# The late table products of a two-layer graph network, each made in four parts behind four gathers

### What does this kernel compute?

```python
xt = jnp.einsum('ni,rio->rno', x, weight)      # 8 relations
messages = xt[edge_type, col]
out = jax.ops.segment_sum(messages, row, num_segments=num_nodes)
x = _layernorm(x + jax.nn.relu(out + bias))
```

### Which lines change?

Each of the 64 products from `TABLED` on is made in four pieces of 256 columns, two for each relation, one behind each of four totals in a row, where it was one product of two matmuls of 512 columns behind one total. The fourth piece signals that the product is done, and ScalarE's eviction moves to that item, three items later than before; it still reads all 512 columns in one instruction. The transpose moves from the fourth to the fifth of every 24 items. The 132 earlier products stay as they are.

```diff
--- before.py
+++ after.py
@@ -58,7 +58,7 @@
 FIRST, BEHIND, TABLED = 4 * EARLY + 36, 2, 4 * EARLY + 112
 TABLE_PACE = 6
 assert T * P >= E and T % 4 == 0 and P < COLS <= 2 * P and BLOCKS > 8
-assert FIRST < TABLED < 4 * W and TABLED % 4 == 0 and 4 * TABLE_PACE > 4
+assert FIRST < TABLED < 4 * W and TABLED % 4 == 0 and TABLE_PACE > 5
 QUAD = 4
 PAIR_T = T // 2
 PAIRS = PAIR_T + W - 1
@@ -379,13 +379,19 @@
         def block_of(i):
             return min((i + W - 1) // BT, BLOCKS - 1)
 
+        PIECES = 2 * KC
+
+        def piece_at(i):
+            n, k = TABLED + i // TABLE_PACE, i % TABLE_PACE
+            return (n, k) if k < PIECES and n < 4 * W else None
+
         def product_at(i):
-            n = TABLED + i // TABLE_PACE
-            return n if i % TABLE_PACE == 0 and n < 4 * W else None
+            n, k = piece_at(i) or (None, None)
+            return n if k == PIECES - 1 else None
 
         def turn_at(i):
             w = TABLED // 4 + i // (4 * TABLE_PACE) + 1
-            return w if i % (4 * TABLE_PACE) == TABLE_PACE // 2 and w < W else None
+            return w if i % (4 * TABLE_PACE) == PIECES and w < W else None
 
         def tiles_for(b):
             if b == 0:
@@ -461,16 +467,23 @@
 
         def product(e, n):
             w, half, q = n // 4, n // 2 % 2, n % 2
-            if n >= TABLED:
-                e.wait_ge(s_xe, n)
-                e.wait_ge(s_xtc, min((n + 3) // 4 + 1, W))
-            elif n >= XT_BANKS:
+            if n >= XT_BANKS:
                 e.wait_ge(s_xe, n - XT_BANKS + 1)
             for k in range(KC):
                 ins = e.matmul(pb[:, xt_bank(n), :], x_t[:, w % 2, k, :],
                                w0[:, k, half * 4 + q * 2:half * 4 + q * 2 + 2, :],
                                start=(k == 0), stop=(k == KC - 1))
             ins.then_inc(s_xm, 1)
+
+        def piece(e, n, m):
+            w, (r, k) = n // 4, divmod(m, KC)
+            if m == 0:
+                e.wait_ge(s_xe, n)
+                e.wait_ge(s_xtc, min((n + 3) // 4 + 1, W))
+            ins = e.matmul(pb[:, TURN_AT, r * D:(r + 1) * D], x_t[:, w % 2, k, :], w0[:, k, n % 4 * 2 + r, :],
+                           start=(k == 0), stop=(k == KC - 1))
+            if m == PIECES - 1:
+                ins.then_inc(s_xm, 1)
 
         def keep_product(e, n):
             half = n // 2
@@ -1062,8 +1075,8 @@
                 total(i)
                 if turn_at(i) is not None:
                     turn_x(e, turn_at(i))
-                if product_at(i) is not None:
-                    product(e, product_at(i))
+                if piece_at(i) is not None:
+                    piece(e, *piece_at(i))
                 if i == T + 5 * PACE:
                     e.wait_ge(s_xe, 4 * W)
                     e.wait_ge(s_wq, 48)
```

### Where does the old version spend its time?

One profiled execution on the slowest core, in us unless ns is written; L12 is line 12 of the kernel. 1 busy time (PEld: TensorE's weight loads), 2 busy tenths in 40 slices (PEclk: granted clock), 3 DMA queues, 4 the chain that ended last, 5 costly groups with the idle time before them and its releaser, 6 DMA issues. The chain is left out here.

```text
span 5130.3 us, 87375 instructions
## 1 busy us (share of the span) xinstructions
PE 4302.3 (84%) x20011; PEld 2917.6 (57%) x20011; DVE 4553.0 (89%) x14060; ACT 2875.0 (56%) x7582; POOL 3175.0 (62%) x3328
## 2 busy tenths in 40 slices
PE   8887777777777777656999999999999999998998
PEld 3444444333333334444577777777777777776666
DVE  5889889999999999666689999999999999998656
ACT  4875545555555555201467777777777777773222
POOL 2036667777777777777467777777777777770000
PEclk9999999999999999878999999999999999999999
DMA  6244444333333333434767777777777777773000
GB/s 201 103 133 131 129 123 127 103 102 103 104 103 100 104 101 105 132 105 141 236 198 216 215 215 215 215 216 216 216 216 216 215 215 216 215 215 106 7 11 32
DMA packets 312395, 779.05 MB, mean 152 GB/s; under 512 B 75107, under 2 KB 131681, under 8 KB 311889
## 3 DMA queue, kind: packets, MB, share of 16 engines
q0 software_dynamic: 212592, 654.04, 44.1%
q1 hardware_dynamic: 95665, 116.48, 7.1%
q10 hardware_dynamic: 3632, 2.88, 0.2%
HBM read 691.52 MB, written 81.59 MB: 151 GB/s over the span
## 5 line engine op out<-in xcount | busy, mean ns | idle before, releaser
L848 POOL DMA_INDIRECT big<-xt_table,big x1617 | 1542.0, 954 | 856.9 <-issue 451.9
L1848 POOL DMA_INDIRECT big<-kv_table,walk_s x1664 | 1579.2, 949 | 534.9 <-issue 467.0
L883 ACT ACTIVATE walk_s<-walk_s,big 128x128 f16<-128x128 f16 x3136 | 1050.7, 394 | 619.0 <-DVE walk_s L1197 615.5
L1053 PE MATMUL pb<-big,walk_s 128*128 128x256 f32 x3234 | 1069.0, 426 | 229.9 <-DMA big<-xt_table,big 128.9
L1887 PE MATMUL pb<-big,early 128*128 128x264 f32 x3328 | 835.1, 394 | 101.4 <-issue 83.5
L1275 DVE TENSOR_TENSOR node_a<-node_a,pb 128x256 f32 (+1 forms) x1617 | 662.8, 410 | 208.1 <-PE pb L1053 193.4
L1871 PE MATMUL pb<-node_a,late 128*128 x3328 | 811.1, 387 | 1.2 <-issue 0.7
L1053 PEld LDWEIGHTS pb<-big,walk_s 128*128 128x128 f32 x3234 | 549.9, 207 | 386.1 <-DMA big<-xt_table,big 175.4
L963 PE MATMUL pb<-walk_s 128*128 128x256 f16 x1568 | 442.6, 287 | 349.0 <-ACT walk_s L883 301.2
L1887 PEld LDWEIGHTS pb<-big,early 128*128 128x128 f32 x3328 | 597.0, 190 | 222.8 <-issue 123.5
L1871 PEld LDWEIGHTS pb<-node_a,late 128*128 128x128 f32 x3328 | 601.4, 191 | 66.3 <-issue 1.8
(11 more groups left out here) (312 smaller groups left out, 5638.7 us busy)
## 6 DMA issues: line engine op xcount, KB each, us to landing
xt_table<-big SPq DMA_DIRECT2D x98, 512.0 KB
big<-kv_table,walk_s POOLq DMA_INDIRECT x1664
big<-xt_table,big POOLq DMA_INDIRECT x1617
late<-pen_table SPq DMA_DIRECT2D x832, 12.1 KB
kv_table<-big SPq DMA_DIRECT2D x49, 256.0 KB, 4.0
x_store<-big SPq DMA_DIRECT2D x49, 128.0 KB, 3.7
big<-x_store SPq DMA_DIRECT2D x6, 1024.0 KB, 8.0
out<-big SPq DMA_DIRECT2D x48, 128.0 KB
```

Of the source, the lines that this page charges most:

```text
L848: e.indirect_dma_start(sum_rows[:, q % SUM_ROWS, k, :], None, rows_of, bass.IndirectOffsetOnAxis(ap=idx_all[:, i:i + 1], axis=0))\
L883: ins = e.activation(hot_v[:, t % SORT_HOTS, v, :], hot_q[:, t % SORT_HOTS, :], ACT.Copy, scale=part_c[:, t:t + 1])
L1053: e.matmul(pb[:, bank, 0:D], one_hot, sum_rows[:, q % SUM_ROWS, k, :], start=True, stop=True)\
L1848: e.indirect_dma_start(rows[:, q % ROW_RING, k, 0:2 * D], None, kv_table, bass.IndirectOffsetOnAxis(ap=src_i[:, i:i + 1], axis=0))\
```

### How fast was the old version?

| | us |
|---|---|
| median of 3 runs | 5127.76 |
| lowest and highest | 5126.65, 5127.80 |
| the profiled execution | 5132.14 |
| its span, first to last instruction | 5130.3 |
| VectorE busy | 4553.0 (89%) |
| TensorE busy | 4302.3 (84%) |
| ScalarE busy | 2875.0 (56%) |
| GpSimd busy | 3175.0 (62%) |

### What was predicted before the run?

VectorE's pace, broken by waits for TensorE's totals, bounds the stretch. Waits of 48.6 us, less 2.9 that stay, 3 for transposes and 6 at block changes, gave 37 us gained: 5095 us profiled, 5091 median; range 5078 to 5112.

### Did it help?

The kernel now needs 0.59% less time.

The changed kernel takes 5098.08 us (5093.68 to 5101.42, 4 runs) against 5127.78 us: 0.9941 of the time before, 95% interval 0.9924 to 0.9958. It gains 29.7 us where 37 were forecast, inside the range. A second set of five runs, beside nine of the kernel before on the same chip, gave 0.9946 (0.9933 to 0.9960). The profiled execution took 5095.9 us.

What follows compares the result with a forecast made beforehand.

Steps and rivals of the forecast that it cites:

- What bounds the stretch: First 379 gather items, with the 64 late products: VectorE is fullest but waits 48.6 us for TensorE's totals.
- The split: Late products on TensorE: four pieces of 0.43 us hold it as long as one product, 1.72 us; added matmuls cost nothing.
- The rival of exposed weight loads: Pieces on TensorE: at 0.81 us each TensorE becomes the bound, 31 us lost, 5159 us; chance 0.07.
- What the last piece leaves on the path: ScalarE's eviction stands behind one piece: gap between totals falls to 2.52 us, 1.25 late, so VectorE does not wait.
- the 0.83 us to spare: Ordinary round: the total is 1.25 us late and VectorE absorbs 2.08, leaving this margin.
- The transposes: 15 transposes right behind the last piece: 2.08 us late, just what VectorE absorbs; 0.2 us each, 3 us of waits.
- The changes of block: Three in the stretch, where VectorE's items are short and TensorE has more to do: 6 us of waits left.
- the 2.9 that stay in any case: VectorE's waits for totals in the stretch, in us, that stay without any product.
- The waits that move: First piece's waits for the earlier eviction and copied transpose, product stores, x tile loads and POOL's gathers: cost nothing.
- given back later: Behind the stretch: POOL is slower, the last gather hardly moves; 0 to 8 us gained, 5120 to 5128 us; chance 0.11.
- The rival that TensorE stays too full: In the stretch TensorE needs 96% of VectorE's time, waits half kept; 16 us gained, 5112 us; chance 0.14.

Runs made afterwards that it cites:

- the later eviction alone: The kernel before, products in one piece, with the eviction of a late product one item later in ScalarE's order: 5080.7 us, 0.9915 of before.

### Why was the prediction right, and where it was off?

*What bounds the stretch* was right: VectorE's pace, broken by waits for totals. Over the kernels that keep all of the work the time follows those waits: 48.6, 34.9, 24.7, 15.3 and 11.2 us at ratios of 1, 0.9964, 0.9946, 0.9938 and 0.9915. The other four, with 6.4 to 8.0 us, lie at 0.9900 to 0.9912, too close together to be put in order.

*The split* was right. A piece holds TensorE for 646.51 - 646.08 = 0.43 us, from its own start to that of the sort right behind it, against 0.43 taken, and its weight loads of 190 ns stay under the streaming. The rival of exposed weight loads fell. By the rule of the Trainium skill, "TensorE: Matmul & The Clock Gate", section "What overlaps and what doesn't", loads of the whole array would not overlap a matmul in flight; the trace decides against it here, with the piece's 0.43 us beside the load's 0.19.

*What the last piece leaves on the path* was right in the gap, 2.53 us against 2.52 forecast, and rounds away from transposes and changes of block show hardly a wait. It was wrong in the 0.83 us to spare. The ordinary round above has none left, because what VectorE could absorb had shrunk from 2.38 + 0.97 to 1.60 + 0.93 us between two totals. The prediction named this as what could make it wrong, a VectorE that absorbs less when three pieces have taken TensorE's spare time; whether the pieces took it or the place of VectorE's short items was not told apart. One sign was off: ScalarE's wait was to fall from 2.64 to 1.35 us a round; on the mean it went from 169.5/58 = 2.92 (the line below) to 127.4/59 = 2.16. In the round above ScalarE stands at the eviction from 648.88 - 2.22 = 646.66 us on, 1.58 before the last piece starts; in the earlier trace rows it did so 0.72 before the product. It comes to the eviction earlier, and the gap is as forecast all the same.

```profile
ACT big L480 <- PE pb L470: 169.5, 58, 9.0
```

*The transposes* are one of two terms that were mis-sized: 3 us in the sum, where 8.9 us of waits stand away from the start and the changes of block, nearly all at a transpose or in the round behind one. Moving them by one item takes away 9.4 us of waits, 5.8 of them away from the changes of block, and moving their copies 17.3 us, 9.3 of them there. I had put two gaps on top of each other, found a lateness of 2.08 us exactly at what VectorE absorbs, and taken 0.2 us each from that. Two things were missing: the lateness that is carried along, for which VectorE has less than 2.08 us left, and TensorE's clock, which falls to 1.2 GHz behind the double idle gap in some of these rounds, so that the totals that follow take 1.06 us and not 0.60.

*The changes of block* are the other, and no smaller: 6 us and a share of the 2.9 that stay in any case, where 14.9 us were found in those places, the first rounds of the stretch among them. They are not the block's own: the kernel before has 23.4 us in the same windows, and the later eviction alone leaves 8.5 there, with pieces as well 4.6. ScalarE's queue made most of them too.

*The waits that move* and *given back later* went as forecast: the last gather comes 32.0 us earlier. That the profiled execution, at 5095.9, lies within a microsecond of the 5095 forecast for it bears out no term of the sum: its waits were 12 us above those forecast, its span shrank by 36.2 us where the last gather moved by 32.0, and the runs spread over 8 us. That the single execution met the forecast was luck; the median, with 29.7 us gained, did not, but stayed in the range.

The rival that TensorE stays too full, with half of the waits kept, described the waits well (23.8 of 48.6) but not their places, nor the time: rounds away from transposes and changes of block are nearly free, and 30 us were gained, not 16.

### What carries over to other kernels?

An in-order engine that waits for another engine's result holds back everything queued behind that wait, so ask of each such wait what stands behind it and who needs that. Moving the reader one step back, behind work that the other engine needs soon, gained 43 us here without touching the long operation; splitting the operation gained 26 to 30 us. Split and late reader together reached the time that the kernel has with the operation left out.

### What did the runs show of the hardware?

TensorE's clock fell to 1.2 GHz in rounds where two idle times of 1.27 and 1.05 us stood close together, as from 470 to 477 us above: the total at 474.68 then took 1.06 us, not 0.60, and VectorE waited 0.53 and 0.28 us for totals. Totals at that clock stand in the profile of before only at changes of block (377 to 380, 559, and 726 to 748 us); the first profile of the changed kernel shows such totals behind 3 of the 15 transposes, the second behind 5, and with the transpose or its copy one item later there are none away from the changes of block. It is not the transpose's own work that brings it on: with 14 transposes left out the clock fell at five places away from the changes of block, behind an idle time of 1.27 us at the eviction and one of 0.50 to 0.54 us behind the copy. One of them, and the granted clock after it (0.50):

```profile
499.11 0.28 PE L979 MATMUL pb<-walk_s 128*128 128x256 f16 x1 [1.27 <-ACT walk_s L899]
...
500.47 0.32 PE L979 MATMUL pb<-walk_s 128*128 128x256 f16 x1 [0.54 <-ACT walk_s L899]
```

```profile
500.70:503.00 2.30, 2.30 (x9) 1.75 (x8) 2.30 (x13) 1.57 (x6) 1.69 (x3) 0.50 0.33 96
```

That the fall of the clock adds to the spread of the changed kernel's runs (5092 to 5101 us) was not tried.
